# A decoder layer on one core: a new order in the prologue, the loads, the weight sum and the loop's iteration

### Which function is being tuned?

```python
x = x + attn(layernorm(x))              # 16 heads of 128, one shared K and V head; V is also the query:
                                        #   scores = v @ k.T / 128, out = (softmax @ v repeated 16 times) @ Wo + bo
x = x + xattn(layernorm(x), ctx, pos)   # 32 heads of 8 over 64 context rows of width 128, axial RoPE on q and k
x = x + ffn(layernorm(x))               # 16 experts of 176, the best 2 of 4 groups, then the best 4 experts;
                                        #   plus a shared expert of 352 for every token
```

### Which lines change?

In the prologue VectorE takes the statistics of tile 0 ahead of the angles of the tables, and ScalarE computes the norm's inverse root, changes its table and evacuates the transposed tile before it makes sine and cosine. The sync queue holds the later loads back until both halves of Wo are in; the semaphore of the first weights covers only what the first projections need. VectorE alone sums Wo, the first half while the second is in flight. The norm statistics of tiles 2 to 15 are taken in three steps at the ends of iterations 0 to 2. In an iteration VectorE's routing chain (`group_maxima` and so on, the old `best_groups` cut into functions), its rotation of the queries and its weighted sum are interleaved in `best_and_rotated`; ScalarE moves the gate's exponential ahead and the keys' evacuation behind the first attention's exponentials; TensorE runs the second half of `av` and the queries ahead of the shared gate, and the rotated queries ahead of the shared lift. The small functions that `best_and_rotated` calls hold the instructions of the old functions in the old order.

```diff
--- before.py
+++ after.py
...
@@ -328,17 +317,19 @@
...
             sp.dma_start(wv_s[:], wv.rearrange("(c p) n -> p c n", p=P)).then_inc(S["w1_in"], 16)
             sp.dma_start(bk_s[:], bk.rearrange("(p a) -> p a", a=1)).then_inc(S["w1_in"], 16)
             sp.dma_start(bv_s[:], bv.rearrange("(p a) -> p a", a=1)).then_inc(S["w1_in"], 16)
-            sp.dma_start(bo_s[:], bo.partition_broadcast(P)).then_inc(S["w1_in"], 16)
-            sp.dma_start(hmask[:], head_mask).then_inc(S["w1_in"], 16)
-            sp.dma_start(xwk_s[:], xwk[0, :, :]).then_inc(S["w1_in"], 16)
+            sp.dma_start(bo_s[:], bo.partition_broadcast(P)).then_inc(S["w2_in"], 16)
+            sp.dma_start(hmask[:], head_mask).then_inc(S["w2_in"], 16)
+            sp.dma_start(xwk_s[:], xwk[0, :, :]).then_inc(S["w2_in"], 16)
             sp.dma_start(ctxK[:], ctxT[:, 0:P]).then_inc(S["ctxK_in"], 16)
+            sp.wait_ge(S["wo0_in"], 16)
+            sp.wait_ge(S["wo1_in"], 16)
+            sp.dma_start(xwq_s[:], xwq[:, :, 0, :]).then_inc(S["xw_in"], 16)
+            sp.dma_start(xres[:, 2:T, :], x[2 * P:TOK, :].rearrange("(t p) d -> p t d", p=P)).then_inc(S["c1_in"], 16)
+            sp.dma_start(xwv_s[:], xwv).then_inc(S["xw_in"], 16)
+            sp.dma_start(xbout_s[:], xbout.partition_broadcast(P)).then_inc(S["xw_in"], 16)
             for dst, src in ((inj, inject_rows), (tri, before), (ones, ones_b), (identb, identity_b), (onesf, ones_f[:, 0:2 * E]),
                              (base_e, region_base), (iota, iota_e), (tokid, token_ids), (tileid, tile_ids), (pad, pad_rows)):
                 sp.dma_start(dst[:], src).then_inc(S["c1_in"], 16)
-            sp.dma_start(xres[:, 2:T, :], x[2 * P:TOK, :].rearrange("(t p) d -> p t d", p=P)).then_inc(S["c1_in"], 16)
-            sp.dma_start(xwv_s[:], xwv).then_inc(S["xw_in"], 16)
-            sp.dma_start(xbout_s[:], xbout.partition_broadcast(P)).then_inc(S["xw_in"], 16)
-            sp.dma_start(xwq_s[:], xwq[:, :, 0, :]).then_inc(S["xw_in"], 16)
             sp.dma_start(xwout_s[:], xwout.rearrange("(c p) n -> p c n", p=P)).then_inc(S["xw_in"], 16)
             sp.dma_start(gate_s[:], gate.rearrange("(c p) n -> p c n", p=P)).then_inc(S["xw_in"], 16)
...
                 pool.memset(vblk[64 * hp:64 * hp + 64, :, :, 16 + hp:17 + hp], 1.0).then_inc(S["vblk_set"], 1)
 
             pool.wait_ge(S["vblk_set"], 3)
-            wosum_part(pool, "wosumP_step", (WOP, 512, 1, WOP), (WOP, D, 0, WOP + D))
...
             for c in range(2):
                 act.dma_start(pos_rows[T * c:T * c + T, :], pos[4 * c, :].rearrange("(t p) -> t p", p=P)).then_inc(S["pos_in"], 16)
             act.dma_start(prob[:].rearrange("p (h n) -> p h n", n=D),
-                          wo.rearrange("(h d) n -> d h n", d=P)[:, 0:8, :]).then_inc(S["wo_in"], 16)
+                          wo.rearrange("(h d) n -> d h n", d=P)[:, 0:8, :]).then_inc(S["wo0_in"], 16)
             act.dma_start(probT[:].rearrange("p c q -> p (c q)").rearrange("p (h n) -> p h n", n=D),
-                          wo.rearrange("(h d) n -> d h n", d=P)[:, 8:16, :]).then_inc(S["wo_in"], 16)
-            act.preload_act_table_set("silu_and_others")
-            act.wait_ge(S["angle_step"], 7)
-            act.activation(rest, angle, ACT.Abs).then_inc(S["table_step"], 1)
-            act.activation(sinq[:], angle, ACT.Sin).then_inc(S["table_step"], 1)
-            act.activation(nsin[:], angle, ACT.Sin, scale=-1.0).then_inc(S["table_step"], 1)
-            act.wait_ge(S["table_step"], 1)
-            act.activation(cosq[:], rest, ACT.Sin, scale=-1.0, bias=1.5707963267948966).then_inc(S["table_step"], 1)
+                          wo.rearrange("(h d) n -> d h n", d=P)[:, 8:16, :]).then_inc(S["wo1_in"], 16)
             act.preload_act_table_set("natural_log_exp_and_others")
 
             def rsqrt(k, t):
...
 
             rsqrt(0, 0)
+            act.preload_act_table_set("silu_and_others")
             next_xn1T(0)
-            act.wait_ge(S["w1_in"], 112)
+            act.wait_ge(S["angle_step"], 7)
+            act.activation(rest, angle, ACT.Abs).then_inc(S["table_step"], 1)
+            act.activation(sinq[:], angle, ACT.Sin).then_inc(S["table_step"], 1)
+            act.activation(nsin[:], angle, ACT.Sin, scale=-1.0).then_inc(S["table_step"], 1)
+            act.wait_ge(S["table_step"], 1)
+            act.activation(cosq[:], rest, ACT.Sin, scale=-1.0, bias=1.5707963267948966).then_inc(S["table_step"], 1)
+            act.preload_act_table_set("natural_log_exp_and_others")
+            act.wait_ge(S["w1_in"], 64)
             next_qkv(0)
...
@@ -661,9 +652,10 @@
                 a, b, c, d = n, n - 1, n - 2, n - 3
                 if live(2):
                     probabilities(c, 1)
+                if live(3):
+                    exp_gate(d)
                 if live(1):
                     queries_in(b)
-                    rotated_keys(b)
                 if live(0):
                     for h in range(2):
                         r = slice(SEQ * h, SEQ * h + SEQ)
@@ -674,23 +666,23 @@
                                 act.wait_ge(S["p1Tp_done"], a)
                         act.activation(p1[r, r], B5[r, r], ACT.Exp, bias=nmx1[r, :], scale=ASCALE,
                                        accum_out=sum1[r, :]).then_inc(S["p1_done"], 1)
-                if live(3):
-                    exp_gate(d)
+                if live(1):
+                    rotated_keys(b)
                 if n < 3:
                     rsqrt(0, n + 1)
-                if n == 2:
+                if n == 3:
                     rsqrt_rest()
                 if early(n) is not None:
                     act.preload_act_table_set("silu_and_others")
                     shared_silu(early(n))
+                if live(1):
+                    rotated_queries(b)
                 if first(a):
                     act.wait_ge(S["fold_step"], 3)
                     act.activation(wu_s[:].rearrange("p c n -> p (c n)"), SB[0][:], ACT.Copy).then_inc(S["fold_step"], 1)
                 if live(0):
                     act.wait_ge(S["p1Tp_done"], a + 1)
                     act.activation(p1T[:], B5[:, 0:P], ACT.Copy).then_inc(S["p1T_ev"], 1)
-                if live(1):
-                    rotated_queries(b)
...
@@ -792,6 +784,10 @@
                 dve.wait_ge(S[LN[k]["rstd"]], t + 1 if k else min(t + 1, 5))
                 dve.tensor_scalar(dst[:], tile_of(xres, t), mv[:, 0:1], rstd[:], ALU.subtract, ALU.mult).then_inc(S[name], 1)
 
+            dve.wait_ge(S["zero_set"], 5)
+            dve.wait_ge(S["x0_in"], 16)
+            ln_stats(0, 0)
+            ln_aggregate(0, 0)
...
             turn(dve.tensor_scalar(angle, angle, PI_IN, -PI_IN, ALU.min, ALU.max))
-            dve.wait_ge(S["zero_set"], 5)
-            dve.wait_ge(S["x0_in"], 16)
-            ln_stats(0, 0)
-            ln_aggregate(0, 0)
             ln_step1(0, 0)
             ln_step2(0, 0)
             ln_step3(0, 0)
             ln_step4(0, 0, xn1, "xn1_done")
-            wosum_part(dve, "wosumD_step", (0, WOP, 1, 0), (0, WOP // 2, 0, WOP // 2), (0, D, 0, D), (0, D, 0, 2 * D))
-            dve.wait_ge(S["wosumD_step"], 4)
-            dve.wait_ge(S["wosumP_step"], 2)
-            dve.tensor_tensor(wosum[:], prob[:, 0:D], prob[:, WOP:WOP + D], op=ALU.add).then_inc(S["wosum_done"], 1)
-
+            def half_sum(h, buf):
+
+                dve.wait_ge(S[f"wo{h}_in"], 16)
+                for k, w in enumerate((1024, 512, D)):
+                    if k:
+                        dve.wait_ge(S["wosum_step"], 3 * h + k)
+                    dve.tensor_tensor(buf[:, 0:w], buf[:, 0:w], buf[:, w:2 * w], op=ALU.add).then_inc(S["wosum_step"], 1)
+
+            half_sum(0, prob[:])
 
             R = 11
 
...
+                turned_back(c)
+
+            def exponential_sum(a):
+
+                dve.wait_ge(S["p1_done"], 2 * a + 2)
+                if not first(a):
+                    dve.wait_ge(S["x1_done"], a)
+                dve.reciprocal(rsum1[:], sum1[:]).then_inc(S["rsum1_done"], 1)
+
+            def queries_sum(b):
+
+                dve.wait_ge(S["qs_done"], b + 1)
+                dve.tensor_tensor(qs[:], qr[:], qs[:], op=ALU.add).then_inc(S["qsum_done"], 1)
+
+            def best_and_rotated(n, a, b, c, d):
+
+                cosine, odd, even = rope(B6, qr, qs, b, "qs_done")
+                if more(n) and not first(d):
+                    normalised(0, n + 1)
+                group_maxima(d)
+                best_two(d)
+                turned_sum(c)
+                best_places(d)
+                sum_reciprocal(c)
+                places_float(d)
+                dve.wait_ge(S["q_done"], b + 1)
+                cosine()
+                groups_hot(d)
+                odd()
+                groups_mask(d)
+                even()
+                masked(d)
+                queries_sum(b)
+                exponential_sum(a)
+                if first(d):
+                    ln_rest()
```

(168 more changed lines are left out.)

### What did one profiled run look like?

The page is one execution under the profiler, slowest core; times in us unless marked ns, Lnnn a source line. Parts: engine busy times, 40 slices in busy tenths (PEclk is TensorE's granted clock), DMA queues, the critical chain, the costliest instruction groups (busy, mean ns, idle before and its releaser), DMA issues. The chain is left out here.

```text
span 577.3 us, 15312 instructions
## 1 busy us (share of the span) xinstructions
PE 490.5 (85%) x4995; PEld 377.9 (65%) x4996; DVE 352.1 (61%) x1276; ACT 247.5 (43%) x700; POOL 271.9 (47%) x270
## 2 busy tenths in 40 slices
PE   0557879999999999999979668999999999999920
PEld 0436657777777777777857555777777777777710
DVE  2765898888988889888896862333333333333325
ACT  2224435665556655556544412343433434343400
POOL 1322125644456444464445351646666665666630
PEclk9997999999999999999988969999999999999975
DMA  7620221223312223122244123778777666666669
GB/s 227 194 97 7 66 68 58 88 77 96 105 58 89 84 90 105 59 88 87 86 140 141 40 79 79 127 142 154 132 119 115 111 109 102 110 107 110 90 140 335
DMA packets 56779, 62.22 MB, mean 108 GB/s; under 512 B 7664, under 2 KB 51088, under 8 KB 56720
## 3 DMA queue, kind: packets, MB, share of 16 engines
q1 hardware_dynamic: 39984, 39.95, 23.4%
q0 software_dynamic: 14448, 19.31, 20.4%
q10 hardware_dynamic: 2288, 2.18, 1.2%
HBM read 33.18 MB, written 28.23 MB: 106 GB/s over the span
## 5 line engine op out<-in xcount | busy, mean ns | idle before, releaser
L1639 PE MATMUL scores<-up_s,xn1T 128*128 x316 | 106.6, 460 | 0.7 <-ACT xn1T L742 0.7
L529 POOL DMA_INDIRECT acc<-yspace,xspace x40 | 62.5, 1562 | 50.8 <-DVE yspace L1224 33.5
L1648 PE MATMUL scores<-down_s,xn2T 88*128 x316 | 82.2, 382 | 0.6 <-ACT xn2T L750 0.6
L1219 DVE TENSOR_TENSOR xn<-xn,scores 128x176 f32<-128x176 f32 x79 | 26.6, 337 | 89.6 <-ACT xn L746 89.6
L529 POOL DMA_INDIRECT acc<-yspace,probT x39 | 60.7, 1557 | 37.9 <-DVE yspace L1224 21.6
L491 POOL TENSOR_TENSOR kr<-kr,ks 128x256 f32<-128x256 f32 x16 | 11.6, 723 | 114.6 <-DVE ks L1122 114.6
L1639 PEld LDWEIGHTS scores<-up_s,xn1T 128*128 128x128 f32 x316 | 53.7, 190 | 17.7 <-issue 0.9
L1648 PEld LDWEIGHTS scores<-down_s,xn2T 88*128 88x128 f32 x316 | 53.7, 190 | 6.2 <-issue 0.8
L750 ACT ACTIVATE xn2T<-scores 88x256 f32<-88x256 f32 x79 | 29.9, 379 | 56.8 <-PE scores L1655 56.8
L746 ACT ACTIVATE xn<-scores 128x176 f32<-128x176 f32 x79 | 25.0, 317 | 64.7 <-PE scores L1639 64.7
L1342 PE MATMUL scores<-xn3T_all,sup_s 128*128 128x128 f32 x360 | 48.4, 288 | 2.7 <-POOL xn3T_all L461 2.7
(11 more groups left out here) (234 smaller groups left out, 1041.9 us busy)
## 6 DMA issues: line engine op xcount, KB each, us to landing
up_s<-in_upw SPq DMA_DIRECT2D x16, 352.0 KB
xspace<-routed SPq DMA_DIRECT2D x40, 136.5 KB
probT<-routed SPq DMA_DIRECT2D x39, 136.5 KB, 2.5
acc<-zeros SPq DMA_DIRECT2D x34, 128.0 KB, 3.0
down_s<-in_downw SPq DMA_DIRECT2D x16, 176.0 KB
routed<-pad SPq DMA_DIRECT2D x17, 136.5 KB, 3.2
xn3T_all<-acc SPq DMA_DIRECT2D x4, 512.0 KB, 6.4
out<-xres SPq DMA_DIRECT2D x4, 512.0 KB, 4.2
```

The costliest lines, as they stand in the source:

```text
L529: pool.indirect_dma_start(acc[k % 2], bass.IndirectOffsetOnAxis(ap=xg[k][:, D:D + 1].bitcast(I32), axis=0), y[k], None, compute_op=ALU.add ...
L1219: dve.tensor_tensor(act_, sil, SB[0][:, INTER:2 * INTER], op=ALU.mult).then_inc(S["a_done"], 1)
L1639: last = pe.matmul(SB[0][:, 0:2 * INTER], xgT[:, h * P:h * P + P], up_s[:, bass.ds(e, 1), h, :].rearrange("p a n -> p (a n)"), start=h == ...
L1648: last = pe.matmul(SB[1 + 2 * (k % 2)][:, 0:D], aT[:, h, :], down_s[:, bass.ds(e, 1), h, :].rearrange("p a n -> p (a n)"), start=h == 0, s ...
```

### How long did it take before?

| | before |
|---|---|
| median of 3 runs | 578.97 us (578.97 to 580.36) |
| profiled execution: its time / span | 579.09 us / 577.3 us |
| PE, PEld busy | 85%, 65% |
| DVE, ACT, POOL busy | 61%, 43%, 47% |
| mean granted TensorE clock | 0.958 of full speed |

### Did it help?

Slower: a run takes 5.2% more time than it did.

The changed kernel takes 609.04 us (median of 4 runs, 606.94 to 612.12), the kernel before 578.97 us: a ratio of 1.0518, 95% interval 1.0469 to 1.0567. The profiled execution took 608.43 us with a span of 606.5 us, 29.2 us more than before.

A forecast was written before the change was run, and what follows sets the result against it. Bounds: before the loop, the output weights' landing and sum; in later iterations, VectorE. Terms: -4.5 - 1 + 3.3 = -2.2 us on 578.97 us, predicting 577 us, range 568 to 587.

The forecast's parts named there:

- strongest way to the slower side: Loop: the shared lift holds the scores back by 0.8 us an iteration, +8.8 us instead of +3.3, giving 582 us.
- account of an iteration: Later iterations: VectorE's 1.4 us pause drops out, but lift and scores follow the queries' sum; 0.3 us worse, 11 times: +3.3 us.
- The lower end of its range: Loop: if the lift hides instead, up to 1.4 us an iteration is won and the time nears 568 us.
- The lift behind the sum: TensorE's 1.50 us lift moves behind the queries' sum, ahead of the 1.12 us scores; maxima start some 0.2 us later.
- the shared down product: Loop, TensorE: at 1.56 us it is longer than a maximum of 1.21 us and adds a little.
- The dropped wait: VectorE's 1.4 us pause ahead of the first attention's reciprocal, eleven times, 15.4 us in all, goes: queries and weighted sum fill it.
- The prologue: Before the loop: summing Wo's first half during the second's flight puts the fold 4.5 us earlier; iterations 1 to 3 gain 1 us.

### Why was the prediction wrong?

The prediction was 577 us, 568 to 587; it put 0.39 on slower, and its strongest way to the slower side gave 582 us. Measured were 609.04 us, against 578.97 us before. The step that failed is its account of an iteration: the sum of the rotated queries was to end 0.9 us earlier, and the shared expert's lift (twelve matmuls on TensorE, costed at 1.50 us), now behind that sum, was to leave a net loss of 0.3 us. An iteration lost 2.5 us. (The lower end of its range does not follow from its terms either: 1.4 us won in each of eleven iterations, beside the 5.5 us ahead of them, would give 558 us.)

**The main cause.** The new order lays a conversion of two numbers a row, on VectorE, inside GpSimd's product of keys and head mask (1.89 us). VectorE is held until that product ends: 1.64 us instead of 0.25 us. The sum of the rotated queries comes late by that, and the change has at the same time put TensorE's shared lift behind that sum. So TensorE stands idle for 1.9 us (0.5 us before), runs the lift only then, in five iterations of eleven at half clock, and VectorE waits for it. With the lift alone put back ahead of the rotated queries the kernel took 587 us; with the product alone moved out of the conversion's way, 589 us; with the lift put back and the conversion moved behind the sum of the queries (the repaired kernel, below), 578 us, 0.4% below the kernel before. Either repair recovers 20 to 22 of the 30 us, both recover all. The two amounts overlap, because either repair shortens TensorE's pause and with that ends the slow lifts. The lift put back together with the product held took 589 us, no less than the hold alone, since there the held product itself came last: the scores waited 0.56 us for it.

**The held conversion: not in the prediction.** The prediction let the sum of the queries end 0.9 us earlier, since the wait for the first attention's exponentials drops out. From the maxima's scaling to the end of that sum it took 6.13 us before and 6.22 us after, means of eleven iterations (158.91 to 165.04 us and 188.45 to 194.66 us in the iterations shown): what the interleaving won went into the hold. The trace of the kernel before showed the danger:

```profile
160.90 1.89 POOL L502 TENSOR_TENSOR kblk<-kT,hmask 128x1024 f32<-128x1024 f32 x1 [1.54 <-ACT kT L646]
...
162.09 0.17 DVE L863 MAX8 gtop<-gmax 128x8 f32<-128x8 f32 x1
...
162.56 0.25 DVE L871 CAST gidf<-gidx 128x2 f32<-128x2 uint32 x1
```

There the conversion stood at 162.56 to 162.81 us and the product ended at 162.79 us, so the old order met it only at its edge. The change moved the conversion ahead, and ScalarE's evacuation of the keys, which releases the product, back. That last move alone, made in the kernel before, cost 11 us.

The Trainium skill states the mechanism ("SBUF — State Buffer", section "Who interferes with whom"): VectorE and GpSimd share a pair of ports, which the one that starts first keeps for its whole instruction; a cast can need the pair, and so can a VectorE instruction with two inputs in SBUF against a GpSimd instruction that reads SBUF. The trace agrees: the conversion ended within 0.03 us of the product's end, and took 0.10 us with no product beside it; the sum of the queries, with both inputs in SBUF, took 0.87 us instead of 0.42 us where it ran into the product, while a maximum (0.17 us at 162.09 us before) and a reciprocal (0.35 us at 191.28 us after) ran through it undelayed.

**The lift behind the sum: right in kind, too small.** The prediction said that the scores would stand behind the lift; with the sum 0.9 us earlier and the maxima 0.2 us later it let the chain from that sum to the maxima grow by 1.1 us. That chain took 2.72 us before. After, it took 4.2 us in the six iterations whose lift ran at the high clock and 5.6 us in the five others (194.66 to 200.26 us in the one shown), 4.81 us in the mean. From the maxima to the next iteration another 0.34 us were lost, where the prediction let the shared down product add a little. So the 2.5 us of an iteration are 0.1 us up to the sum, 2.1 us behind it and 0.3 us behind the maxima. The term left out of the lift is the clock: behind the pause of 1.86 us the granted clock was 0.50 and the lift took 2.77 us, not the 1.50 us of the row it was costed by. Five iterations of 21.2 us in place of 19.8 us make some 7 of the 30 us. A product's row holds at the clock at which it ran; moved behind a pause it has to be costed again.

**The dropped wait: right, and worth nothing.** The prediction dropped VectorE's wait of 1.4 us for the first attention's exponentials, and it did go, 15.4 us in eleven iterations. In the repaired kernel VectorE waits 15.6 us in as many iterations, now for TensorE's scores and products, and an iteration takes 17.93 us against 17.96 us. The wait had hidden TensorE's chain from the queries to the scores; taken away, that chain ends last: in the repaired kernel the sum of the queries does end 1.1 us earlier (5.00 us behind the scaling), and the maxima come 0.75 us later behind the sum than before and the next iteration 0.34 us later behind the maxima.

**The prologue: right on the spot, lost on the way.** The sum of the output weights was forecast 4.5 us earlier, with 1 us more in iterations 1 to 3; it is 4.0 us earlier. But iteration 1 starts only 2.1 us earlier and iteration 4 0.9 us, instead of 5.5 us. In the profiled run TensorE's products between 24 and 30 us take 1.7 to 1.9 times as long as the same ones of before (1.91 against 1.03 us for the last of them); the granted clock is recorded there as 1.00, so that the reason stays open. In iterations 1 to 3 the hold acts already (the sum of the queries took 1.35 and 0.88 us instead of 0.42 us, the first conversion 1.22 us), and the granted clock from 50 to 87 us was 0.83 to 0.93, against 0.97 to 1.00 before. Nor is the lead steady: in the profiles of the seven kernels with the new prologue iteration 4 started between 83.4 and 88.6 us, against 87.0 us before. The repaired kernel, at 0.9960 of the kernel before with an iteration of the same length, leaves some 2 us for it (0.4 to 4.3 us by the interval); but in its own profile iteration 4 starts 1.4 us later than before, so no trace shows where they are won.

### What carries over to other kernels?

Before an instruction of VectorE is moved, look up what GpSimd does at its new place and which instruction releases GpSimd's: a cast or an operation with two inputs in SBUF, however small (here 128x2 elements), can take as long as what is left of GpSimd's instruction. Work of an engine that runs in program order and needs nothing from a late producer belongs ahead of the wait for it, not behind: here it filled the pause of 1.9 us, and the lift ran at full clock each time. When two suspects stand on one chain, repair each alone and then both, and see that the repair doesn't put a new last arrival in place of the old one.

### What was not expected of the hardware?

TensorE's granted clock fell to half behind a pause of 1.86 us in the loop, but not behind every one: after pauses of 1.87 us and 1.86 us in neighbouring iterations the lift took 1.50 us and 2.77 us. So iterations with the same instructions were of two lengths, 19.8 and 21.2 us; why the clock fell in some and not in others, no run here shows.

A conversion of 128x2 elements ranged from 0.10 us, with GpSimd idle, to 1.65 us: in the profile the hold counts as busy time of VectorE, not as a wait. It shows only in the mean of one: in eleven iterations the conversions took 18.1 us of VectorE's busy time instead of 2.7 us.
